# Splitting the experts' weights in a gated attention and mixture-of-experts block: two of three passes moved from GpSimd to ScalarE, one piece a turn

**Profile.** One profiled execution on the slowest core, in us unless ns is written; L12 is line 12 of the kernel. 1 busy time (PEld: TensorE's weight loads), 2 busy tenths in 40 slices (PEclk: granted clock), 3 DMA queues, 4 the chain that ended last, 5 costly groups with the idle time before them and its releaser, 6 DMA issues.

```text
span 851.2 us, 20921 instructions
## 1 busy us (share of the span) xinstructions
PE 788.5 (93%) x7117; PEld 588.4 (69%) x7118; DVE 618.5 (73%) x1308; ACT 495.4 (58%) x1599; POOL 410.9 (48%) x559
## 2 busy tenths in 40 slices
PE   5688899789999999999999999789999999999994
PEld 5356667566776777767767766667767777777773
DVE  3886798977888887887887877656687555555553
ACT  2378568657877868868868865825433333333331
POOL 2012235967636646655555652244466444454444
PEclk9898999989999999999999999999999999999998
DMA  8905721003003003013002001123467544432431
GB/s 265 327 10 172 244 41 33 1 1 105 8 3 105 6 16 93 3 30 83 1 30 82 2 20 57 51 71 49 77 130 143 104 82 70 71 64 53 69 65 19
DMA packets 58790, 60.74 MB, mean 71 GB/s; under 512 B 8912, under 2 KB 52560, under 8 KB 58704
## 3 DMA queue, kind: packets, MB, share of 16 engines
q1 hardware_dynamic: 42976, 42.19, 17.9%
q0 software_dynamic: 14304, 16.87, 11.6%
q10 hardware_dynamic: 1424, 0.55, 0.3%
HBM read 36.28 MB, written 25.13 MB: 72 GB/s over the span
## 4 chain that ended last, share of the span: by engine, by line
PE 61%; DVE 18%; ACT 13%; issue 4%; DMA 1%; POOL 1%; SPq 0%; ACTq 0%; DVEq 0%; POOLq 0%
PE banks L1737 15%; PE banks L1602 12%; PE banks L1640 10%; PE banks L1755 8%; ACT big L1007 7%; PE banks L1670 4%; DVE big L1210 3%; PE banks L1622 3%; PE banks L1745 2%; PE banks L1654 2%; PE banks L1730 2%; DVE nmax L1197 2%; DVE big L1191 2%; ACT big L1015 2%; ACT big L999 1%
## 5 line engine op out<-in xcount | busy, mean ns | idle before, releaser
L937 POOL DMA_INDIRECT out<-big,mn x78 | 121.4, 1556 | 130.2 <-DVE big L1488 114.4
L1640 PE MATMUL banks<-mn,big 128*128 128x256 f16 x1536 | 179.5, 274 | 3.3 <-DVE big L1210 3.3
L1007 ACT ACTIVATE big<-big,nmax 128x64 f32<-128x64 f32 x512 | 170.2, 337 | 11.5 <-DVE nmax L1197 10.9
L1640 PEld LDWEIGHTS banks<-mn,big 128*128 128x128 f16 x1536 | 150.9, 98 | 27.9 <-issue 3.9
L1737 PE MATMUL banks<-big,mn 128*128 x936 | 165.2, 313 | 4.3 <-DVE mn L1480 2.4
L1602 PE MATMUL banks<-xt_hi,mn 128*128 128x512 f16 x512 | 159.0, 382 | 6.4 <-DVE mn L1157 5.7
L1079 ACT ACTIVATE mn<-banks,t_sc 128x352 f32<-128x352 f32 x78 | 43.3, 555 | 163.0 <-PE banks L1737 162.9
L1737 PEld LDWEIGHTS banks<-big,mn 128*128 128x128 f16 x936 | 90.0, 98 | 41.9 <-issue 7.0
L982 ACT ACTIVATE big<-banks 128x1024 f16<-128x1024 f32 x64 | 64.9, 1014 | 84.0 <-PE banks L1602 84.0
L1484 DVE TENSOR_TENSOR mn<-banks,mn 128x384 f16<-128x384 f32 x78 | 43.5, 558 | 91.9 <-ACT mn L1073 91.7
L906 POOL TENSOR_TENSOR big<-big,rinv 128x1024 f32<-128x1024 f32 x32 | 60.9, 1904 | 81.8 <-DVE rinv L1204 72.6
(11 more groups left out here) (227 smaller groups left out, 1291.3 us busy)
## 6 DMA issues: line engine op xcount, KB each, us to landing
mn<-expert_rows SPq DMA_DIRECT2D x78, 129.0 KB, 2.1
big<-in_w_gu_t SPq DMA_DIRECT2D x8, 704.0 KB, 6.8
out<-x_res SPq DMA_DIRECT2D x8, 512.0 KB, 3.0
x_res<-in_x SPq DMA_DIRECT2D x7, 512.0 KB, 8.6
expert_rows<-big SPq DMA_DIRECT2D x17, 129.0 KB, 3.3
big<-in_wq_t SPq DMA_DIRECT2D x4, 512.0 KB, 11.8
ctx_t_s<-in_ctx_t SPq DMA_DIRECT2D x8, 256.0 KB, 3.1
ctx_s<-in_ctx SPq DMA_DIRECT2D x8, 256.0 KB, 3.7
```

What stands on the lines that cost most here:

```text
L937: pool.indirect_dma_start(out_rows, bass.IndirectOffsetOnAxis(ap=xg[i][:, D + 1:D + 2].bitcast(I32), axis=0), ys[i], None, bounds_check=B ...
L1007: e = act.activation(one, one, ACT.Exp, bias=nmax[:, i:i + 1], accum_out=rsum[:, i:i + 1])
L1640: mm = pe.matmul(acc[:, j, :], o[:, hh, j * P:(j + 1) * P], w[:, h, :], start=(h == 0 and n == 0 and j % 2 == 0), stop=(h == H - 1 and n = ...
```

**Starting point.**

| what | value |
|---|---|
| median of 3 runs | 851.23 us (851.11 to 853.09) |
| the profiled execution's own time | 853.01 us |
| its span | 851.2 us |
| granted TensorE clock, mean | 0.982 |
| TensorE busy | 788.5 us, 93% |
| VectorE busy | 618.5 us, 73% |
| ScalarE busy | 495.4 us, 58% |
| GpSimd busy | 410.9 us, 48% |
| chain that ended last | TensorE 61%, VectorE 18%, ScalarE 13%, GpSimd 1% |

**Computes.**

```python
def block(x, ctx, mask, g_xattn, g_ffn, Wq, Wk, Wv, Wo, gate_w, gate_b, bias, w_gate_up, w_down):
    # x: 64 x 64 x 256 (4096 tokens), ctx: 64 x 64 x 128, 16 heads of 128 on 8 key/value heads
    q, k, v = heads(layernorm(x) @ Wq), heads(ctx @ Wk), heads(ctx @ Wv)
    attn = softmax(q @ k.T / sqrt(128) + mask)
    x = x + tanh(g_xattn) * (attn @ v) @ Wo
    h = layernorm(x)                                  # 8 experts, the best 2 for each token
    routing = softmax(h @ gate_w.T + gate_b) + bias
    w, idx = top_k(routing, 2)
    y = 0
    for e in range(8):
        g, u = split(h @ w_gate_up[e].T)              # 2 x 352
        y += (silu(g) * u) @ w_down[e].T * comb[:, e] # comb: w where e was chosen, else 0
    return x + tanh(g_ffn) * y
```

**Modification.** GpSimd keeps one pass of each piece, the subtraction. ScalarE does the scaled copy and the rounding, in every turn from `u = 6` to `u = 29`, one piece a turn, between its first `xm_high` of the turn and its wait for the row maxima. Before, GpSimd did two pieces in turn 5, two in turn 6, three in turn 7, two in turn 8, and later two or one in some turns. Since there is one `split_tmp`, ScalarE waits for the subtraction of the piece before, and GpSimd for the rounding of its own. A constant and its memset go.

```diff
-        SPLITS = {5: ((0, 0), (0, 1)), 6: ((0, 2), (1, 0)), 7: ((1, 1), (1, 2), (2, 0)), 8: ((2, 1), (2, 2))}
-        for e in range(3, E):
-            SPLITS[Q * (e - 1) + 3] = ((e, 0), (e, 1))
-            SPLITS[Q * e] = ((e, 2),)
+        PIECE_AT = {6 + 3 * e + i: (e, i) for e in range(E) for i in range(3)}
...
-        def expert_split(pool, e, i):
+        def piece_of(e, i):
             first, n, which = pieces[i]
+            return (3 * e + i, split_tmp[:, 0:n], ew32[:, e, first:first + n], ew16[:, e, 2 * first:2 * first + n],
+                    ew16[:, e, 2 * first + n:2 * (first + n)], f_scale[:, e, which:which + 1])
+
+        def expert_high(act, e, i):
+            k, tmp, full, hi, lo, scale = piece_of(e, i)
             if i == 0:
-                pool.wait_ge(s_fch, FCH * (e + 1))
...
-            steps = ((tmp, full, f_scale[:, e, which:which + 1].to_broadcast([P, n]), ALU.mult), (hi, tmp, c_one[:].to_broadcast([P, n]), ALU.mult), (lo, tmp, hi, ALU.subtract))
-            for k, (out, a, b, op) in enumerate(steps):
-                pool.tensor_tensor(out, a, b, op).then_inc(s_fsp, 1)
-                pool.wait_ge(s_fsp, 9 * e + 3 * i + k + 1)
+                act.wait_ge(s_fch, FCH * (e + 1))
+            if k >= 1:
+                act.wait_ge(s_fsp, k)
+            act.activation(tmp, full, ACT.Copy, scale=scale).then_inc(s_fsa, 1)
+            act.wait_ge(s_fsa, 2 * k + 1)
+            act.activation(hi, tmp, ACT.Copy).then_inc(s_fsa, 1)
+
+        def expert_low(pool, e, i):
+            k, tmp, full, hi, lo, scale = piece_of(e, i)
+            pool.wait_ge(s_fsa, 2 * k + 2)
+            pool.tensor_tensor(lo, tmp, hi, ALU.subtract).then_inc(s_fsp, 1)
...
-                    for e, i in SPLITS.get(u, ()):
-                        expert_split(pool, e, i)
+                    if u in PIECE_AT:
+                        expert_low(pool, *PIECE_AT[u])
...
                     if more:
                         xm_high(u + 1, 0)
+                    if u in PIECE_AT:
+                        expert_high(act, *PIECE_AT[u])
                     act.wait_ge(s_max, u + 1)
                     exponentials(u, 0)
...
-                pe.wait_ge(s_fsp, 9 * E)
+                pe.wait_ge(s_fsp, 3 * E)
```

More of the change, by code:

```diff
@@ L329, in bass_flamingo_gated_block @@
         ones_sq = sb("ones_sq", [P, P], F16)
-        c_one = sb("c_one", [P, 1])
         place = sb("place", [P, TILES], I32)
@@ L389, in bass_flamingo_gated_block @@
         s_fch = sem("expert_scale_step")
-        s_fsp = sem("expert_split_step")
+        s_fsa = sem("expert_high_step")
+        s_fsp = sem("expert_low_ready")
         s_rs = sem("stats_step")
@@ L431, in over_j @@
             return v.unsqueeze(1).to_broadcast([P, J, v.shape[-1]])
-        IOTAS = 18
+        IOTAS = 17
         RS, NW, SH, SM, TK, SL, PC = 4, 14, 2, 4, 11, 5, 2
@@ L858, in _ @@
                 made(pool.memset(c_neg[:], -1.0))
-                made(pool.memset(c_one[:], 1.0))
                 made(pool.iota(place[:], pattern=[[P, TILES]], base=0, channel_multiplier=1))
```

**Estimate beforehand.** TensorE was taken to set the pace over most turns, except turn 7, where it waits for VectorE. From 851.2 us, 7.8 us gained there and 0.8 us charged for ScalarE gave 844.2 us, range 841.0 to 849.5.

**Effect.** New time over old: 1.0091, so slower.

The change makes the kernel slower: 859.24 us (median of 4 runs, 858.81 to 861.48) against 851.17 us for the kernel before, measured beside it. The ratio is 1.0091, with a 95% interval of 1.0068 to 1.0115. The profiled execution spans 857.0 us.

A forecast was written before the change was run, and what follows sets the result against it.

The forecast's parts named there:

- What bounds the kernel: In most turns TensorE sets the pace, busy 99.83 of 100 us (300 to 400 us); relieving GpSimd gains nothing.
- Turn 7: Three pieces split in a row; TensorE idles 6.67 us waiting for slow VectorE; leaving one subtraction gains 7.8 us together.
- GpSimd's dense stream: In turn 7 it keeps VectorE from memory; relief returns about 6.5 of TensorE's 6.67 us idle time.
- low clock: In turn 7 the mean granted clock of 0.80 goes with the stall and should vanish too, worth 1.3 us.
- ScalarE's added work: 24 pieces, about 1.5 us a turn, mostly absorbed by ScalarE's idle time; 0.8 us charged for all turns together.
- The way to the other side: ScalarE's 1.5 us delays maxima and outputs; TensorE meets 0.5 us in each of 24 turns: 855.4 us; chance of slower 0.11.

**Why the prediction was wrong.**

The forecast was 844.2 us, faster by 7 us; the kernel took 859.24 us against 851.17 us, slower by 8 us. The main cause: ScalarE's two passes, 1.7 us a turn, stand ahead of the exponentials, and in the turns that lost time ScalarE had too little slack from there to the rounding of the head outputs, for which VectorE and then TensorE wait. With the schedule of the change alone, and all passes left on GpSimd, the kernel took 840.45 us, so moving the passes to ScalarE in this place costs about 19 us; with the same passes at the end of the turn it took 844.26 us, and with the passes in their place but cut to one column 840.95 us.

**What bounds the kernel.** Attention runs in turns, each on a quarter of the heads, counted by q = 0 to 3. The prediction said that TensorE sets the pace in most turns and that relieving GpSimd gains nothing there. The first held: in the kernel before, TensorE is busy for 99.83 us from 300 to 400 us. The second was nearly right. Spreading the pieces of the weights over the turns, with GpSimd's work the same, made the turns with q = 3 0.49 us shorter, because a small step of VectorE that GpSimd holds took 1.21 instead of 1.69 us.

**Turn 7.** The prediction said that GpSimd's dense stream held VectorE, and that 6.5 us and 1.3 us of low clock would come back, 7.8 us together. The mechanism was right, and so was the size: turn 7 took 24.43 us, 7.75 us more than the later turns with q = 3. The trace of the kernel before shows the hold. While VectorE made the four context scalings, GpSimd made four passes back to back, and the last scaling ended at 168.98 us, 0.08 us behind the last pass:

```profile
162.82 6.16 DVE L1149 TENSOR_SCALAR ctx_s<-ctx_s,scale_of,mask_tok 128x128 f32<-128x128 f32 x4
...
162.70 1.49 POOL L699 TENSOR_TENSOR big<-big 128x704 f16<-128x704 f32 x1
164.27 1.47 POOL L699 TENSOR_TENSOR big<-big,f_scale 128x768 f32<-128x768 f32 x1
165.81 1.47 POOL L699 TENSOR_TENSOR big<-big,c_one 128x768 f16<-128x768 f32 x1
167.36 1.54 POOL L699 TENSOR_TENSOR big<-big 128x768 f16<-128x768 f32 x1
```

The low clock took 1.3 us on the sixteen products of the head outputs (3.23 us, against 1.93 us with the schedule alone). After the change the mask and the four context scalings take 0.41 and 1.10 us, as in the timeline of VectorE in turn 7; the line between (`ctx_t_lo`) still meets the one subtraction and takes 1.80 us:

```profile
157.03 0.48 DVE L1147 TENSOR_SCALAR ctx_t_hi<-ctx_t_s,scale_of 128x512 f16<-128x512 f32 x1
157.54 1.80 DVE L1149 SCALAR_TENSOR_TENSOR ctx_t_lo<-ctx_t_s,scale_of,ctx_t_hi 128x512 f16<-128x512 f32 x1
159.27 0.41 DVE L1151 TENSOR_SCALAR mask_b<-mask_u 128x512 bf16<-128x512 uint8 x1
159.60 1.10 DVE L1156 TENSOR_SCALAR ctx_s<-ctx_s,scale_of,mask_tok 128x128 f32<-128x128 f32 x4
```

Turn 7 became 6.64 us shorter; the 1.1 us to the 7.75 are what every turn with q = 3 loses by ScalarE's lateness (below). The prediction did not see that turn 8 held a gain too. In the kernel before it was 1.48 us longer than the later turns with q = 0, since GpSimd's passes held two small routing steps of VectorE (0.19 us each when free), and TensorE waited 1.4 us for the positions:

```profile
182.28 0.67 DVE L555 TENSOR_TENSOR rt<-ex,rsum 128x32 f32<-128x32 f32 x1
183.43 1.20 DVE L573 TENSOR_TENSOR key<-rt,big 128x32 f32<-128x32 f32 x1
```

The change gained only 0.19 us of it, as its own subtraction holds such a step in that turn. With the new schedule and all passes on GpSimd, turns 7 and 8 together got 9.7 us shorter (24.43 to 16.19 us and 16.61 to 15.14 us), against 6.83 us with the change. Of the 2.9 us between, 0.7 us go to the subtraction in turn 8 and about 0.5 us to VectorE's small steps for an expert's scale just ahead of turn 7 (2.90 against 2.44 us from the reciprocal of the row sums to the first low output), and the rest to ScalarE's lateness. The Trainium skill, SBUF — State Buffer, section "Who interferes with whom", says that a VectorE instruction with two inputs in SBUF contends with a GpSimd instruction that reads SBUF, and that of two instructions that want the shared ports the one issued first has them for its whole length while the other is blocked. By that rule a VectorE operation of 0.2 us can take as long as the rest of the GpSimd operation that it meets; the trace agrees, with the addition of 0.19 us that takes 1.30 us and ends 0.05 us behind a subtraction that had started before it.

**ScalarE's added work: the step that failed.** The prediction sized the two passes at 1.5 us (0.88 + 0.79 us or 0.93 + 0.84 us were measured). Then it said that they are mostly absorbed, since ScalarE idles 1.25 us before its first copy of the turn and about 3.9 us a turn in all, and that what comes later is still ahead of TensorE's need in most turns; it charged 0.8 us for all turns together. The idle time was real but on the wrong side: it stands ahead of the passes, where ScalarE waits for TensorE's product, and no idle time ahead of an operation takes up what is added behind it. Some slack stood behind the passes too: ScalarE's waits ahead of the outputs' rounding fell from 18.5 to 6.8 us between 180 and 530 us, and turns with q = 1 lost nothing. But it was not in every turn. What had to be read was the slack behind them, and the other thing that TensorE waits for. The prediction's sum looked at ScalarE's second copy of TensorE's products (`xm_high`) and not at the head outputs, whose banks the next turn's products overwrite. In the kernel before, in a turn with q = 1, ScalarE runs without a pause to the outputs' rounding, and VectorE frees the first bank 0.34 us before TensorE overwrites it. With the change that moment came 1.40 us later in the turn; less 0.34 us it is 1.06 us, and the turns that follow, those with q = 2, became 1.03 us longer. Turns with q = 3 lost 1.10 us or a little more and turns with q = 0 1.12 us, 15.6 us in fourteen turns instead of 0.8 us; about 2.6 us of this are the subtraction's (next paragraph). Cutting the passes to one column, with every wait and the whole subtraction in place, brought the turns with q = 2, 3 and 0 to 15.60, 16.92 and 15.34 us from 16.63, 17.79 and 16.25 us. The subtraction then came too early to hold the addition, so these figures hold both effects.

**The subtraction, not foreseen at all.** GpSimd's remaining pass starts when ScalarE has rounded, in turns with q = 0 just as VectorE goes through the routing choice in small steps. One addition of 0.19 us took 1.30 to 1.48 us in each of the six turns with q = 0 from 8 to 28. With the subtraction cut to one column those turns went from 16.25 to 15.62 us, and turn 8 from 16.42 to 15.72 us, 3.2 us over turns 5 to 27; the other 0.49 us a turn are ScalarE's lateness again.

**The way to the other side** was named in the prediction, ScalarE's time reaching TensorE through the outputs among others, at 0.5 us in each of 24 turns, 855.4 us. It was this way, with 1.1 us in fourteen turns, but it was given a chance of 0.11, and the range ended at 849.5 us.

With the passes at the end of the turn, the turns with q = 3 are 17.24 us, against 16.19 us with the schedule alone. The holds on VectorE's scale steps account for it: there GpSimd's subtraction and its normalisation hold one step each (0.58 and 1.83 us, where a free step takes 0.17 us), and the stretch from the reciprocal of the row sums, through these steps, to VectorE's first low output takes 3.45 us, against 2.43 us.

What stays open: why the stretch ahead of turn 5 (118.2 to 120.3 us) and the one behind the start of turn 31 (311.8 to 316.7 us) differ between the kernels; one execution of each was profiled.

**What to carry to other kernels.**

The idle share of an engine says how much could be added, not where. Take the slack between the new work and the next thing that a critical engine waits for from it, and follow the engine through to the last operation of the turn that frees a buffer; idle time ahead of the new work counts only if the work can start there. When a change bundles a new schedule with a new engine, price the two apart: here the schedule was worth 11 us and the engine cost more than that.

**What the runs showed of the hardware.**

A GpSimd operation on SBUF held small VectorE operations for the rest of its length: an addition of 128x32 took 1.30 instead of 0.19 us under a subtraction of 1.47 us, a 128x2 step of the scale 1.83 instead of 0.17 us under a normalisation of 1.90 us. More GpSimd work can therefore mean less delay: where GpSimd was already in a pass of 1.37 us when the chain of small steps began, the hold was 1.04 us, and where it was free and just starting the normalisation it was about 1.5 us. Where the end of a subtraction and then the normalisation met the chain, two steps were held, for 2.1 us together.

The granted clock of 0.80 from 163 to 180 us went with TensorE's stall of 6.7 us. From 163 to 168 us TensorE was busy for 1.78 us at the full clock; then it idled, and in shorter stretches the clock was 0.50 of the full one (1.2 of 2.4 GHz) while it idled and when it began to work again. It was 1.00 by 176 us, just behind the start of turn 8 (175.4 us), so turn 8 was not long by the clock:

```profile
168.00:170.00 2.00, 0.00 (x0) 0.00 (x0) 2.00 (x3) 0.00 (x0) 1.92 (x2) 0.50 0.00 0
172.00:174.00 2.00, 2.00 (x17) 1.68 (x16) 1.15 (x4) 0.23 (x1) 1.65 (x2) 0.50 0.00 0
176.00:178.00 2.00, 2.00 (x40) 1.39 (x37) 2.00 (x4) 0.60 (x2) 1.92 (x2) 1.00 0.00 0
```

In every kernel that split one piece of the weights a turn the granted clock is 1.00 from 163 to 180 us. With the schedule alone it fell again elsewhere, to 0.52 from 515 to 518 us, behind TensorE's waits of 4.4 us in turn 30.
